# The squares of q and k: made by ACT from the SBUF copy, in two buffers, in place of GpSimd's pass

## The chip, the core and the metric

The kernel runs on one core of a Trainium2 chip, in one launch. The metric is the device time of one execution in microseconds (us). The core's engines are named as in the profile: PE is TensorE's matmul and PEld its weight load, DVE is VectorE, ACT is ScalarE, POOL is GpSimd, SP is SyncE, whose queue issues all DMAs of this kernel.

## The reference

Eight batches of 512 tokens, 128 features each, go through one adaptive-layernorm transformer block. Per batch, cut to what matters:

```
h   = layernorm(x) * (1 + ca) + sa
h   = rmsnorm(h) * norm_w
q, k, v = h @ Wq, h @ Wkv                 # 16 heads of 64 features
q   = q / max(norm(q), 1e-12) * (gq + 1) * 8      # per token and head
k   = k / max(norm(k), 1e-12) * (gk + 1) * 8
sim = tanh(q k^T / 50) * 50 / 8
x   = x + ga * (softmax(sim) v) @ Wo
h   = layernorm(x) * (1 + cb) + sb
x   = x + gb * (routed mixture of 16 experts, 4 per token, + a shared expert)(h)
```

The change is about `norm(q)` and `norm(k)`: the sum of 64 squares for each token and head, of q and of k.

## The kernel before

**Order of the work.** Everything is ordered by hand. Each engine runs its own list of instructions, written as a function `slot(b, h)` for batch b and head h, and the engines meet at semaphores only. `run` (L379) calls the slots for b = -1 to 7 and 16 heads each, then some slots behind the last batch; the program is unrolled. A slot number is s = 16 b + h; slots with b = -1 are the load stage, in which weights are split into two parts and the first batch's projections are made. In one slot an engine works for several heads and tokens at once: the attention of head h, the projection of q and k for the tile of 128 tokens and four heads that is numbered s + 12, the projection of V for tile s + 8, the transposition of q and k for tile s + 5, and, in slots with h = 7 to 15 of batches 1 to 8, one step (tile) of the previous batch's experts.

**A tile of q and k.** PE multiplies it into PSUM bank M6 (the load stage uses M7), 256 columns of q and 256 of k (L732). ACT copies it to `qk` in SBUF (L548). Its squares go to `sq`, a buffer of 128 x 512, and DVE sums them in groups of 64 into `ss` (L1052, in the slot after that of the copy). There are two ways to make the squares. For the first 27 tiles (`SQUARES_ACT`, the slots up to batch 0, head 14) ACT makes them from the PSUM bank right after the copy (L553, counted by `sqa_d`), waiting first for the last reduction, and PE waits for `sqa_d` before it writes that bank again (L723, L749). For the other 101 tiles POOL makes them from `qk` (L431, counted by `sq_d`), again behind the last reduction:

```python
hold(pool, ss_rdy, a)
nc.gpsimd.tensor_tensor(sq[:], qk[:, par, t]..., qk[:, par, t]..., ALU.mult).then_inc(sq_d, 1)
pool.wait_ge(sq_d, a + 1 - SQUARES_ACT)
```

Then POOL multiplies the k half of `qk` in place by the gains `gam` (L435). Once in four slots (h = 0, 4, 8, 12) DVE turns the sums into factors `hn` by Newton steps (`inverse_roots`, L973); at h = 0 and 4 they hold the next batch's layernorm and rmsnorm factors as well. POOL multiplies `qk` by `hn` (L461) and splits it into two fp16 parts `qks` (L466, L470); PE transposes them into M6 (L684) and ACT evacuates that to `QK` (L503). SP swaps the halves of K with two DMAs per group of four tiles (L410, L411).

**POOL's slot**, in order: the square (L431), the gain (L435), `ph`, the fp16 part of the exponentials (L442, waits for ACT's second exponential of the head), at h = 3 and 6 the lower part of `hQ` or of `h2` (L450, L454), then L461, L466, L470.

**ACT's slot**: at even feature tiles the gate's tanh (L607), QK (L503), the second half of the head's exponential (L493), layernorm work at h = 1, 2, 4 and 5 (L512 makes `xh` with the factors `nb1`, L529 with `nb2`), the copy of q and k (L548) and the square (L553), another gate, the first half of the next head's tanh (L484), V's evacuation (L570), the second tanh, at odd heads the evacuation of the transposed heads `OT` (L590), and the first half of the next exponential.

**PE's slot**: gate and up products of the experts into bank M7 (L842), transposes, scores (L648), the q and k projection, the second scores, V's projection (L752, also in M6, after the copy of q and k), the spread of the routing weights (L850), and the product of probabilities and V, `values` (L665 to L667). That product waits for DVE's `pl` of its head and for `O_sb` of the one before.

**DVE's slot**: the gate's two steps (L1109, L1115), the reduction (L1052), the rest of V (L1063, behind ACT's evacuation), routing, `hj` (L1077), `pl`, the remainder of the exponentials over `ph` (L1081), the normalised output `O_sb` (L1094), with the inverse roots ahead of it in their slots.

Of the kernel before, what the change touches and what calls it, by code (L numbers as in the profile page):

```python
# [33 lines left out]
P = 128  # L34
# [4 lines left out]
DH = 64  # L39
# [14 lines left out]
LN_EPS = 1e-5  # L54
RMS_EPS = 1.1920928955078125e-07
NORM_MIN = 1e-12
SQUARES_ACT = HEADS + 11
RING = 2 * GH
UPPER = -4096
ROUTE_SCALE = 2.5  # L60
# [6 lines left out]
def block_kernel(nc, x, wqkv, wo, wg, wu, wd, wr, gq, gk, nw, ebias, cT, wmod, out):  # L67
    ctx = ExitStack()
    with ctx:
        def sb(name, shape, dt=F32):  # L70
            return ctx.enter_context(nc.sbuf_tensor(name, shape, dt))
# [4 lines left out]
        def sem(name):  # L76
            return ctx.enter_context(nc.semaphore(name))
# [41 lines left out]
        ms = sb("ms", [P, NT])  # L119
        ss = sb("ss", [P, 2, NT, 2 * GH])  # L120
        qk = sb("qk", [P, 2, NT, 2, GW])
        sq = sb("sq", [P, 2 * GW])
        qks = sb("qks", [P, 2, 2 * GH, 2, DH], F16)
        QK = sb("QK", [P, 2, RING, SEQ], F16)
        KS = sb("KS", [P, RING, SEQ], F16)
# [61 lines left out]
        def proj_banks(b):  # L187

            return (M7, ACC) if isinstance(b, int) and b < 0 else (M6, M6)
# [149 lines left out]
        hQ_rdy = sem("hQ_rdy")  # L339
        h2_split = sem("h2_split")  # L340
        sqa_d = sem("sqa_d")
        sq_d = sem("sq_d")
        kg_d = sem("kg_d")
        qn_d = sem("qn_d")
        qhi_d = sem("qhi_d")
# [12 lines left out]
        def live(b, h, ahead=0):  # L358

            return not isinstance(b, int) or 0 <= HEADS * b + h + ahead < LAST  # L360

        def act_squares(b):

            return isinstance(b, int) and b < 1

        def batch(b):
            return not isinstance(b, int) or 0 <= b < NB
# [23 lines left out]
        with nc.Block() as block:  # L391
# [25 lines left out]
            def _(pool):  # L417
                def slot(b, h):
                    i, s = h % GH, HEADS * b + h
                    if live(b, h, 11):  # L420

                        par, g, t = ((h + 11) // GH) % 2, (h + 11) % HEADS // GH, (h + 11) % NT
                        a = s + 11
                        hold(pool, qk_ev, a + 1)
                        if first(b, 0) and a == 0:
                            pool.wait_ge(gam_rdy, 1)
                        if act_squares(b):
                            pool.wait_ge(sqa_d, a + 1)
                        else:
                            hold(pool, ss_rdy, a)  # L430
                            nc.gpsimd.tensor_tensor(sq[:], qk[:, par, t].rearrange("p r n -> p (r n)"),  # L431
                                                    qk[:, par, t].rearrange("p r n -> p (r n)"),
                                                    ALU.mult).then_inc(sq_d, 1)
                            pool.wait_ge(sq_d, a + 1 - SQUARES_ACT)
                        nc.gpsimd.tensor_tensor(qk[:, par, t, 1], qk[:, par, t, 1], gam[:, GW * g:GW * g + GW],  # L435
                                                ALU.mult).then_inc(kg_d, 1)
                    if live(b, h):
# [38 lines left out]
            def _(act):  # L476
# [18 lines left out]
                def slot(b, h):  # L495
# [46 lines left out]
                    if live(b, h, 12):  # L542

                        par, a = ((h + 12) // GH) % 2, s + 12
                        act.wait_ge(qk_ps, a + 1)
                        if not isinstance(b, int) or a >= 8:
                            act.wait_ge(qlo_rdy, a - 8 + 1)
                        nc.scalar.activation(qk[:, par, i].rearrange("p r n -> p (r n)"), proj_banks(b)[0][:],  # L548
                                             ACT.Copy).then_inc(qk_ev, 1)
                        if isinstance(b, int) and a < SQUARES_ACT:  # L550
                            if a:
                                act.wait_ge(ss_rdy, a)
                            nc.scalar.activation(sq[:], proj_banks(b)[0][:], ACT.Square).then_inc(sqa_d, 1)  # L553
                    if h == 3 and batch(b + 1):

                        act.wait_ge(hQ_up, b + 2)
# [7 lines left out]
                    if live(b, h, 8):  # L564

                        g, a = (h + 8) % HEADS // GH, s + 8
                        act.wait_ge(v_ps, a + 1)
                        if h == 8:
                            act.wait_ge(rV_rdy, b + 2)
                        nc.scalar.activation(Vh[:, i, GH * g:GH * g + GH, 0:DH],  # L570
                                             proj_banks(b)[1][:, 0:GW].rearrange("p (h d) -> p h d", d=DH), ACT.Copy,
                                             scale=rV[:, i:i + 1]).then_inc(v_ev, 1)
                    if tile == 0:
                        gate(b, tile, 1)
                    tanh(b, h, 1)
# [44 lines left out]
            def _(pe):  # L620
# [49 lines left out]
                def slot(b, h):  # L670
# [19 lines left out]
                    if h == 2 and batch(b + 1):  # L690

                        pe.wait_ge(xh_rdy, NT * (b + 2))
                        if isinstance(b, int) and b == 0:
                            pe.wait_ge(sqa_d, 12)
                        if live(b, h, -3):
                            pe.wait_ge(ot_rdy, PAIRS * b)
                        transpose4(M7, lambda t: xh[:, t, :]).then_inc(xT_ps, 1)
# [17 lines left out]
                    if live(b, h, 12):  # L715

                        g = (h + 12) % HEADS // GH
                        if h == 4:
                            pe.wait_ge(hQ_hi, b + 2)
                            pe.wait_ge(hQ_rdy, b + 2)  # L720
                        if first(b, 0):
                            if live(b, h, 11):
                                pe.wait_ge(sqa_d, s + 12)  # L723
                        elif live(b, h, 5):
                            pe.wait_ge(t_ev, s + 5 + 1)
                        elif live(b, h, 7):
                            pe.wait_ge(v_evac, s + 8)
                        elif live(b, h, 11):
                            pe.wait_ge(qk_ev, s + 12)
                        if isinstance(b, int) and s + 12 in range(0, HEADS, GH):  # L730
                            pe.wait_ge(w_rdy, g + 1 if g < 3 else GROUPS + 2)
                        mm3(proj_banks(b)[0][:], part(hQ, slice(i * P, (i + 1) * P)),  # L732
                            part(wqkv_sb, g, slice(0, 2 * GW))).then_inc(qk_ps, 1)
# [4 lines left out]
                    if live(b, h, 8):  # L738
# [4 lines left out]
                        if first(b, 0):  # L743
                            if live(b, h, 7):
                                pe.wait_ge(v_evac, s + 8)
                        elif live(b, h, 12):
                            pe.wait_ge(qk_ev, s + 13)
                            if isinstance(b, int) and s + 12 < SQUARES_ACT:
                                pe.wait_ge(sqa_d, s + 13)  # L749
                        elif live(b, h, 5):  # L750
                            pe.wait_ge(t_ev, s + 6)
                        mm3(proj_banks(b)[1][:, 0:GW], part(hV, slice(i * P, (i + 1) * P)),  # L752
# [172 lines left out]
            def _(dve):  # L925
# [92 lines left out]
                def slot(b, h):  # L1018
# [26 lines left out]
                    if live(b, h, 11):  # L1045

                        par, t = ((h + 11) // GH) % 2, (h + 11) % NT
                        if act_squares(b):
                            dve.wait_ge(sqa_d, s + 11 + 1)
                        else:  # L1050
                            dve.wait_ge(sq_d, s + 11 + 1 - SQUARES_ACT)
                        V.tensor_reduce(ss[:, par, t, :], sq[:].rearrange("p (h d) -> p h d", d=DH),  # L1052
                                        AX_X, ALU.add).then_inc(ss_rdy, 1)
                    between(b, h, 1)
                    between(b, h, 2)
# [284 lines left out]
```

## Time and profile before

| | |
|---|---|
| median of 3 runs | 1272.75 us (1271.61 to 1275.71) |
| profiled execution, its own time | 1273.69 us |
| its span, first to last instruction | 1271.9 us |
| mean granted TensorE clock | 0.95 of full speed |
| busy PE / PEld / DVE / ACT / POOL | 1019.0 / 721.3 / 923.0 / 888.2 / 1055.6 us |
| load stage, to head 0's first exponential | about 85 us |
| one of batches 2 to 5, from its first exponential to the next batch's | 143.2 to 143.3 us (batch 1: 147.8) |

The span is one execution as the profiler saw it; the time beside it is that execution's own, and the median is over runs without the profiler's view. In the rows, `<-` in a name parts what is written from what is read, `[x <-E n]` says that the engine sat idle for x us and that instruction n on engine E ended that, and L numbers are lines of the kernel.

### The profile page before, as it was taken

To read this page: it belongs to the slowest core of one execution; us is meant where nothing else is said; L and a number is where in the kernel's file an instruction comes from. 1 tells how busy PE (TensorE), PEld (TensorE's weight loads), DVE (VectorE), ACT (ScalarE), POOL (GpSimd) and SP (SyncE) were. 2 spreads that over 40 slices of the span, in tenths; PEclk is the share of its full clock that TensorE was granted. 3 is DMA by queue.
4 is the path that set the end of the run, shared out by engine and by line. 5 is a ranking of instruction groups with operands and counts; after the bars stand their busy time and mean duration, and the time that the engine had idled before them with its cause. 6 is when DMAs were issued, how large, how long until landed. Compare 5 with 4: busy or idle time off the path is not lost. (4 is left out here: it accounts for less than half of the span.)

```text
span 1271.9 us, 27415 instructions
## 1 busy us (share of the span) xinstructions
PE 1019.0 (80%) x10662; PEld 721.3 (57%) x10662; DVE 923.0 (73%) x2029; ACT 888.2 (70%) x1268; POOL 1055.6 (83%) x774
## 2 busy tenths in 40 slices
PE   2467777878898798878898798978898798978767
PEld 2245555556665566556665566656665566655544
DVE  4755566677877878787877878787877877776646
ACT  1368787677778777777778777777778777776511
POOL 2578898899999999999999999999999999993200
PEclk9978898889999999989999999989999999989979
DMA  5001000100010000100010000100010000100000
GB/s 184 0 18 26 18 18 18 34 18 18 2 43 18 18 19 18 44 18 18 2 42 19 19 18 18 43 18 18 2 34 18 18 18 19 34 18 18 1 17 9
DMA packets 19649, 30.16 MB, mean 24 GB/s; under 512 B 2112, under 2 KB 14400, under 8 KB 19392
## 3 DMA queue, kind: packets, MB, share of 16 engines
q1 hardware_dynamic: 19520, 28.40, 8.2%
q8 instruction: 85, 1.39, 0.4%
q14 instruction: 44, 0.36, 0.1%
HBM read 9.52 MB, written 2.10 MB: 9 GB/s over the span
## 5 line engine op out<-in xcount | busy, mean ns | idle before, releaser
L1081 DVE TENSOR_TENSOR pl<-pr,ph 128x2048 f16<-128x2048 f32 x128 | 345.4, 2698 | 14.9 <-POOL ph L442 14.4
L442 POOL TENSOR_SCALAR ph<-pr 128x2048 f16<-128x2048 f32 x128 | 243.3, 1901 | 81.2 <-ACT pr L493 81.2
L493 ACT ACTIVATE pr<-pr 128x1024 f32<-128x1024 f32 x256 | 270.8, 1058 | 0.0
L484 ACT ACTIVATE pr<-S 128x1024 f32<-128x1024 f32 x256 | 261.4, 1024 | 0.4 <-PE S L649 0.4
L665 PE MATMUL O<-Vh,ph 128*128 128x65 f16 x2048 | 214.1, 199 | 4.3 <-DVE O_sb L1094 4.3
L466 POOL TENSOR_SCALAR qks<-qk 128x512 f16<-128x512 f32 x128 | 207.5, 1621 | 11.2
L666 PE MATMUL O<-Vl,ph 128*128 128x64 f16 x2048 | 213.4, 198 | 0.0
L667 PE MATMUL O<-Vh,pl 128*128 128x65 f16 x2048 | 213.2, 199 | 0.0
L648 PE MATMUL S<-QK 128*128 128x512 f16 x512 | 201.9, 394 | 3.5 <-DMA KS<-QK 3.5
L665 PEld LDWEIGHTS O<-Vh,ph 128*128 128x128 f16 x2048 | 195.3, 101 | 9.3 <-issue 4.3
L649 PE MATMUL S<-QK,KS 128*128 128x512 f16 x512 | 199.4, 389 | 0.0
L666 PEld LDWEIGHTS O<-Vl,ph 128*128 128x128 f16 x2048 | 195.3, 102 | 6.4 <-issue 3.1
L470 POOL TENSOR_TENSOR qks<-qk,qks 128x512 f16<-128x512 f32 x128 | 187.8, 1467 | 10.7
L667 PEld LDWEIGHTS O<-Vh,pl 128*128 128x128 f16 x2048 | 195.2, 101 | 0.0
L503 ACT ACTIVATE QK<-M 128x1024 f16<-128x1024 f16 x128 | 131.0, 1023 | 36.6 <-PE M L684 34.5
L431 POOL TENSOR_TENSOR sq<-qk 128x512 f32<-128x512 f32 x101 | 154.2, 1527 | 0.0
L461 POOL TENSOR_TENSOR qk<-qk,hn 128x512 f32<-128x512 f32 x128 | 149.9, 1171 | 4.9 <-DVE hn L999 4.9
L1063 DVE SCALAR_TENSOR_TENSOR Vl<-M,rV,Vh 128x256 f16<-128x256 f32 x120 | 57.7, 481 | 116.0 <-ACT Vh L570 115.2
L1052 DVE TENSOR_REDUCE ss<-sq 128x8 f32<-128x512 f32 x128 | 87.2, 681 | 62.3 <-POOL sq L431 59.5
L625 PE MATMUL M<-wqkv_sb,hQ 128*128 128x512 f32 x128 | 81.1, 633 | 52.8 <-ACT QK L503 28.7
L435 POOL TENSOR_TENSOR qk<-qk,gam 128x256 f32<-128x256 f32 x128 | 100.0, 781 | 26.9 <-ACT sq L553 10.9
L607 ACT ACTIVATE xh<-M 128x256 f32<-128x256 f32 x126 | 48.4, 384 | 93.7 <-PE M L627 89.5
(206 smaller groups left out, 2214.2 us busy)
## 6 DMA issues: line engine op xcount, KB each, us to landing
KS<-QK SPq DMA_DIRECT2D x64, 256.0 KB, 3.7
x_in<-in_x SPq DMA_DIRECT2D x8, 256.0 KB, 3.0
x<-in_x SPq DMA_DIRECT2D x8, 256.0 KB, 3.4
out<-hb SPq DMA_DIRECT2D x8, 256.0 KB, 2.8
pr<-in_wqkv SPq DMA_DIRECT2D x1, 1536.0 KB, 9.1
OT<-in_wg SPq DMA_DIRECT2D x1, 576.0 KB, 11.2
OT<-in_wu SPq DMA_DIRECT2D x1, 576.0 KB, 12.1
wd_sb<-in_wd SPq DMA_DIRECT2D x1, 576.0 KB, 13.0
```

The lines of the kernel that those rows point to most:

```text
L431: nc.gpsimd.tensor_tensor(sq[:], qk[:, par, t].rearrange("p r n -> p (r n)"), qk[:, par, t].rearrange("p r n -> p (r n)"), ALU.mult).then_ ...
L442: nc.gpsimd.tensor_scalar(ph[:, h % 2].rearrange("p a q -> p (a q)"), pr[:, h % 2].rearrange("p a q -> p (a q)"), 1.0, 0.0, ALU.mult, ALU. ...
L466: nc.gpsimd.tensor_scalar(qks[:, (h + 7) % 2, :, 0, :], qk[:, par, t].rearrange("p r (h d) -> p (r h) d", d=DH), 1.0, 0.0, ALU.mult, ALU.a ...
L470: nc.gpsimd.tensor_tensor(qks[:, (h + 7) % 2, :, 1, :], qk[:, par, t].rearrange("p r (h d) -> p (r h) d", d=DH), qks[:, (h + 7) % 2, :, 0, ...
L484: nc.scalar.activation(pr[:, k, 2 * u:2 * u + 2, :], S[u][:], ACT.Tanh, scale=QSCALE * QSCALE / SOFTCLAMP).then_inc(tanh_d, 1)
L493: nc.scalar.activation(half, half, ACT.Exp, scale=SOFTCLAMP * DH ** -0.5).then_inc(exp_d, 1)
L648: mm(S[u][:, a, :], QK[:, 1, r, ks], QK[:, 0, r, :], start=True, stop=False)
L649: last = mm(S[u][:, a, :], KS[:, r, ks], QK[:, 0, r, :], start=False, stop=True)
L665: mm(o, ph[:, k % 2, t, qs], Vh[:, t, k, :], start=(t == 0), stop=False)
L666: mm(o[:, 0:DH], ph[:, k % 2, t, qs], Vl[:, t, k, :], start=False, stop=False)
L667: last = mm(o, pl[:, k % 2, t, qs], Vh[:, t, k, :], start=False, stop=(t == NT - 1))
L1081: V.tensor_tensor(pl[:, h % 2], pr[:, h % 2], ph[:, h % 2], ALU.subtract).then_inc(plo_rdy, 1)
```

## The change

ACT makes the squares of all 128 tiles from `qk` in SBUF. It does so behind V's evacuation and ahead of the second tanh (of the gate, where tile is 0), waits for its own copy and for the reduction of the tile two before, and writes to one of two buffers. POOL's pass, its two waits and the semaphore `sq_d` go. POOL's gain and DVE's reduction wait for `sqa_d` in every slot. PE waits for the copy (`qk_ev`), where it waited for the square.

```diff
@@ -54,7 +54,6 @@
 LN_EPS = 1e-5
 RMS_EPS = 1.1920928955078125e-07
 NORM_MIN = 1e-12
-SQUARES_ACT = HEADS + 11
 RING = 2 * GH
 UPPER = -4096
 ROUTE_SCALE = 2.5
@@ -119,7 +118,7 @@
         ms = sb("ms", [P, NT])
         ss = sb("ss", [P, 2, NT, 2 * GH])
         qk = sb("qk", [P, 2, NT, 2, GW])
-        sq = sb("sq", [P, 2 * GW])
+        sq = sb("sq", [P, 2, 2 * GW])
         qks = sb("qks", [P, 2, 2 * GH, 2, DH], F16)
         QK = sb("QK", [P, 2, RING, SEQ], F16)
         KS = sb("KS", [P, RING, SEQ], F16)
@@ -339,7 +338,6 @@
         hQ_rdy = sem("hQ_rdy")
         h2_split = sem("h2_split")
         sqa_d = sem("sqa_d")
-        sq_d = sem("sq_d")
         kg_d = sem("kg_d")
         qn_d = sem("qn_d")
         qhi_d = sem("qhi_d")
@@ -358,10 +356,6 @@
         def live(b, h, ahead=0):
 
             return not isinstance(b, int) or 0 <= HEADS * b + h + ahead < LAST
-
-        def act_squares(b):
-
-            return isinstance(b, int) and b < 1
 
         def batch(b):
             return not isinstance(b, int) or 0 <= b < NB
@@ -424,14 +418,7 @@
                         hold(pool, qk_ev, a + 1)
                         if first(b, 0) and a == 0:
                             pool.wait_ge(gam_rdy, 1)
-                        if act_squares(b):
-                            pool.wait_ge(sqa_d, a + 1)
-                        else:
-                            hold(pool, ss_rdy, a)
-                            nc.gpsimd.tensor_tensor(sq[:], qk[:, par, t].rearrange("p r n -> p (r n)"),
-                                                    qk[:, par, t].rearrange("p r n -> p (r n)"),
-                                                    ALU.mult).then_inc(sq_d, 1)
-                            pool.wait_ge(sq_d, a + 1 - SQUARES_ACT)
+                        pool.wait_ge(sqa_d, a + 1)
                         nc.gpsimd.tensor_tensor(qk[:, par, t, 1], qk[:, par, t, 1], gam[:, GW * g:GW * g + GW],
                                                 ALU.mult).then_inc(kg_d, 1)
                     if live(b, h):
@@ -547,10 +534,6 @@
                             act.wait_ge(qlo_rdy, a - 8 + 1)
                         nc.scalar.activation(qk[:, par, i].rearrange("p r n -> p (r n)"), proj_banks(b)[0][:],
                                              ACT.Copy).then_inc(qk_ev, 1)
-                        if isinstance(b, int) and a < SQUARES_ACT:
-                            if a:
-                                act.wait_ge(ss_rdy, a)
-                            nc.scalar.activation(sq[:], proj_banks(b)[0][:], ACT.Square).then_inc(sqa_d, 1)
                     if h == 3 and batch(b + 1):
 
                         act.wait_ge(hQ_up, b + 2)
@@ -570,6 +553,14 @@
                         nc.scalar.activation(Vh[:, i, GH * g:GH * g + GH, 0:DH],
                                              proj_banks(b)[1][:, 0:GW].rearrange("p (h d) -> p h d", d=DH), ACT.Copy,
                                              scale=rV[:, i:i + 1]).then_inc(v_ev, 1)
+                    if live(b, h, 12):
+
+                        par, a = ((h + 12) // GH) % 2, s + 12
+                        act.wait_ge(qk_ev, a + 1)
+                        if a >= 2:
+                            act.wait_ge(ss_rdy, a - 1)
+                        nc.scalar.activation(sq[:, a % 2], qk[:, par, i].rearrange("p r n -> p (r n)"),
+                                             ACT.Square).then_inc(sqa_d, 1)
                     if tile == 0:
                         gate(b, tile, 1)
                     tanh(b, h, 1)
@@ -691,7 +682,7 @@
 
                         pe.wait_ge(xh_rdy, NT * (b + 2))
                         if isinstance(b, int) and b == 0:
-                            pe.wait_ge(sqa_d, 12)
+                            pe.wait_ge(qk_ev, 12)
                         if live(b, h, -3):
                             pe.wait_ge(ot_rdy, PAIRS * b)
                         transpose4(M7, lambda t: xh[:, t, :]).then_inc(xT_ps, 1)
@@ -720,7 +711,7 @@
                             pe.wait_ge(hQ_rdy, b + 2)
                         if first(b, 0):
                             if live(b, h, 11):
-                                pe.wait_ge(sqa_d, s + 12)
+                                pe.wait_ge(qk_ev, s + 12)
                         elif live(b, h, 5):
                             pe.wait_ge(t_ev, s + 5 + 1)
                         elif live(b, h, 7):
@@ -745,8 +736,6 @@
                                 pe.wait_ge(v_evac, s + 8)
                         elif live(b, h, 12):
                             pe.wait_ge(qk_ev, s + 13)
-                            if isinstance(b, int) and s + 12 < SQUARES_ACT:
-                                pe.wait_ge(sqa_d, s + 13)
                         elif live(b, h, 5):
                             pe.wait_ge(t_ev, s + 6)
                         mm3(proj_banks(b)[1][:, 0:GW], part(hV, slice(i * P, (i + 1) * P)),
@@ -1045,11 +1034,8 @@
                     if live(b, h, 11):
 
                         par, t = ((h + 11) // GH) % 2, (h + 11) % NT
-                        if act_squares(b):
-                            dve.wait_ge(sqa_d, s + 11 + 1)
-                        else:
-                            dve.wait_ge(sq_d, s + 11 + 1 - SQUARES_ACT)
-                        V.tensor_reduce(ss[:, par, t, :], sq[:].rearrange("p (h d) -> p h d", d=DH),
+                        dve.wait_ge(sqa_d, s + 11 + 1)
+                        V.tensor_reduce(ss[:, par, t, :], sq[:, (s + 11) % 2].rearrange("p (h d) -> p h d", d=DH),
                                         AX_X, ALU.add).then_inc(ss_rdy, 1)
                     between(b, h, 1)
                     between(b, h, 2)
```

## Rows read from the trace of the kernel before

**Rows 1.** The page's first part: busy us (share of the span) and instructions by engine.

```profile
PE 1019.0 (80%) x10662; PEld 721.3 (57%) x10662; DVE 923.0 (73%) x2029; ACT 888.2 (70%) x1268; POOL 1055.6 (83%) x774
```

**Rows 2.** Windows of batch 0 and batch 3: length, then PE, PEld, DVE, ACT, POOL, PEclk, DMA.

```profile
85.00:215.20 130.20, 95.71 (x1120) 66.56 (x1118) 75.52 (x140) 105.62 (x145) 111.60 (x78) 0.91 0.08 19
506.30:649.50 143.20, 122.46 (x1340) 88.08 (x1339) 111.74 (x249) 109.28 (x157) 136.29 (x99) 0.98 0.09 22
```

**Rows 3.** Lines L431 (POOL) and L1081 (DVE): ns min/median/max.

```profile
L431 POOL TENSOR_TENSOR sq<-qk x101: 1032/1041/3097, 219.5 to 1115.9; 128x512 f32<-128x512 f32 x101
L1081 DVE TENSOR_TENSOR pl<-pr,ph x128: 2279/2539/3302, 90.7 to 1208.3; 128x2048 f16<-128x2048 f32 x128
```

**Rows 4.** Timeline of feature slots of batch 3: start us, duration us; ACT, then DVE.

```profile
613.25 0.60 ACT L590 ACTIVATE OT<-M 128x512 f32<-128x512 f32 x1 [1.07 <-PE M L634]
622.15 0.39 ACT L607 ACTIVATE xh<-M 128x256 f32<-128x256 f32 x1 [0.46 <-PE M L627]
...
617.57 0.69 DVE L1052 TENSOR_REDUCE ss<-sq 128x8 f32<-128x512 f32 x1 [1.23 <-POOL sq L431]
618.54 0.42 DVE L1109 SCALAR_TENSOR_TENSOR xh<-xh,M 128x256 f32<-128x256 f32 x1 [0.28 <-ACT xh L607]
```

**Rows 5.** Timeline of head 6 of batch 4, ACT: a copy from SBUF, the next.

```profile
705.80 0.62 ACT L560 ACTIVATE h<-hj 128x512 fp32r<-128x512 f32 x1
706.32 1.02 ACT L484 ACTIVATE pr<-S 128x1024 f32<-128x1024 f32 x1
```

**Rows 6.** Waits in the load stage, 28 to 85 us (total, times, longest); DVE's timeline.

```profile
ACT sq L553 <- DVE ss L1052: 20.2, 6, 6.7
DVE Vl L1063 <- ACT Vh L570: 12.1, 8, 2.7
...
58.50 0.49 DVE L1063 SCALAR_TENSOR_TENSOR Vl<-ACC,rV,Vh 128x256 f16<-128x256 f32 x1 [1.03 <-ACT Vh L570]
67.30 0.48 DVE L1063 SCALAR_TENSOR_TENSOR Vl<-ACC,rV,Vh 128x256 f16<-128x256 f32 x1 [1.75 <-ACT Vh L570]
```

**Rows 7.** Batch 0: ACT's waits for reductions; timeline of its second group, DVE and PE.

```profile
ACT sq L553 <- DVE ss L1052: 11.3, 3, 4.4
...
130.32 0.41 DVE L1094 TENSOR_TENSOR O_sb<-O,rd 128x256 f32<-128x256 f32 x1
...
132.89 0.28 PE L665 MATMUL O<-Vh,ph 128*128 128x65 f16 x1
```

**Rows 8.** Timeline of head 0 of batch 4: POOL, DVE, ACT.

```profile
651.70 1.04 POOL L431 TENSOR_TENSOR sq<-qk 128x512 f32<-128x512 f32 x1
653.52 1.89 POOL L442 TENSOR_SCALAR ph<-pr 128x2048 f16<-128x2048 f32 x1
655.38 1.03 POOL L461 TENSOR_TENSOR qk<-qk,hn 128x512 f32<-128x512 f32 x1
...
655.44 3.12 DVE L1081 TENSOR_TENSOR pl<-pr,ph 128x2048 f16<-128x2048 f32 x1 [0.51 <-POOL ph L442]
...
651.37 1.06 ACT L493 ACTIVATE pr<-pr 128x1024 f32<-128x1024 f32 x1
662.09 1.65 ACT L512 ACTIVATE xh<-x_in,nb,hn 128x128 f32<-128x128 f32 x4 [1.45 <-DVE nb L1002]
```

**Rows 9.** Timeline of heads 3 and 4 of batch 4, DVE.

```profile
684.05 2.98 DVE L1081 TENSOR_TENSOR pl<-pr,ph 128x2048 f16<-128x2048 f32 x1
692.44 3.12 DVE L1081 TENSOR_TENSOR pl<-pr,ph 128x2048 f16<-128x2048 f32 x1
```

**Rows 10.** Heads 6 and 7 of batch 4: timeline of POOL and PE; a window.

```profile
705.99 1.04 POOL L431 TENSOR_TENSOR sq<-qk 128x512 f32<-128x512 f32 x1
709.67 1.26 POOL L454 TENSOR_TENSOR h<-aux,hj 128x512 fp32r<-128x512 f32 x1
...
711.03 0.35 PE L625 MATMUL M<-h,wg_sb 128*128 128x256 f32 x1 [3.00 <-issue]
...
711.40:714.80 3.40, 3.40 (x18) 2.35 (x18) 3.30 (x12) 1.91 (x3) 3.23 (x3) 0.50 0.00 0
```

## The prediction, made before the changed kernel ran

> **What bounds the kernel now.** I read the profile in five steps. First, the busy times: POOL leads with 83% of the span, but PE, DVE and ACT stand between 70% and 80% [rows 1]. Then two stretches: batch 0, whose squares ACT already makes, takes 130.2 us, and batch 3, whose squares POOL makes, takes 143.2 us; in the latter POOL is busy 136.3 us [rows 2]. That looks like a POOL bound, but busy time is not work: a square costs POOL 1041 ns in the median and up to 3097, and the 2.06 us between them are nearly the 2.28 that DVE's split `pl` (L1081) takes at least [rows 3]. Once in each slot a POOL instruction that has started stands still under `pl`, and this is booked as busy. Batch 0 has no mixture of experts behind it, so its 13 us are not the price of the squares either.
>
> Third, the timeline of a feature slot (heads 8 to 15, where the previous batch's experts run). Here the reader should look for who waits for POOL. DVE's reduction waits 1.23 us for POOL's square, but the next thing DVE needs, the gate's tanh, is not there yet: DVE waits 0.28 us more, for ACT [rows 4]. ACT in turn waits for PE (0.46 us before the next gate, 1.07 us before the evacuation of the transposed heads) and PE for DVE's `hb`. So in these slots the ring PE to ACT to DVE to PE over bank M7 is closed, and POOL, nearly full, runs beside it. Fourth and fifth, the load stage, batch 0 and heads 0 to 7, where I do find POOL or the square on the path; they are the terms of the sum.
>
> **The change, part by part.** *Removed:* 101 POOL squares of 1.04 us [rows 3]. *Added:* 101 ACT squares of 128x512 from SBUF. ACT's nearest row, a copy of that size from SBUF, is 0.62 us long, and the next instruction starts 0.52 us after it [rows 5]; I take 0.52, the upper end is 0.62. *Moved:* the 27 squares that ACT made from PSUM, between the copy of q,k and the first tanh, come to stand behind the evacuation of V, and PE no longer waits for them before it overwrites the bank. A second buffer lets a square run while the reduction of the last one is still waiting. No DMA is issued by any moved step; SP's swaps of K wait for the QK evacuations and follow them.
>
> *ACT's 0.52 us.* It stands between the V evacuation and the second tanh, and the first half of the next exponential is queued behind it. In an odd feature slot the 1.07 us wait hides it. In an even one 0.46 us are free [rows 4], so 0.06 us stick out, four times a batch: 0.25 us a batch, 1.5 us over batches 1 to 6. In heads 0 to 7 longer waits cover it, such as ACT's 1.45 us for the layernorm factors in (a) below. If the cover were gone everywhere, it would be 101 x 0.52 = 52 us, the third rival.
>
> *Load stage (to 85 us).* ACT's single buffer chains three engines: the square waits for DVE's reduction (20.2 us in six waits), which sits behind DVE's splitting of the weights; PE's projection waits for the square; and the V evacuation behind the square keeps DVE waiting 12.1 us [rows 6]. DVE splits all the weights here, so I count only its idle time as winnable. Five of its eight waits are 1.03 us and one is 1.75 us, each following a reduction that released a square [rows 6]: 6.9 us that go altogether, as V's evacuation now comes ahead of the square. Of the other 5.2 us I count 2, because no square stands any more between the copy and PE's next projection. **9 us**, from 4 (other chains, such as the swap of K, take over) to 13 (all of its waits).
>
> *Batch 0.* Three times, after a group's inverse roots, ACT's square waits for a reduction, 11.3 us in all [rows 7], and the first tanh, the V projection and the product with V wait behind it. What is late next is the normalised output of the head before: it ends at 130.73, and the product with V began at 132.89 [rows 7]. So 2.1 us come back, not 4.4; three times makes 6 us. An estimated 0.5 us in the first slot and 1 us at the turn to batch 1, as in (a) below, come on top. **7.5 us**, 4 to 9.
>
> *Batches 1 to 6, heads 0 to 7.* (a) Head 0: POOL's square starts at 651.70, and `ph` only at 653.52, while its exponential ended at 652.43; `pl` waits 0.51 us for `ph`, and then for the multiplication that POOL began at 655.38, so it takes 3.12 in place of 2.28 us. The inverse roots, the factors and ACT's `xh` follow `pl` [rows 8]. Without the square POOL can start `ph` at about 652.5, its multiplication ends at 655.5, `pl` at 657.65 in place of 658.57: 0.95 us. (b) Heads 3 and 4: `pl` is lengthened to 2.98 and 3.12 us, and the second layernorm, respectively the roots, hang on its end [rows 9]. Against 2.28 us they can give back 0.70 and 0.84 us, and POOL's lead of one square another 1.04; I take 1.6, from 0.5 to 2.6. (c) Head 6: POOL's square at 705.99 pushes the split of `h2` (L454) to 709.67 to 710.93, and PE's first gate product starts at 711.03 after 3.00 us of idleness. After that PE runs at half the clock, 0.50 for 3.4 us [rows 10]. Two squares fewer, this slot's and the last one's, put L454 2 x 1.04 = 2.1 us earlier, well within the 3.00. I take 2.1, from 1.0 (one square) to 2.5 (with the clock kept at its upper level). The sum is 0.95 + 1.6 + 2.1 - 0.25 = 4.4 us a batch, six times: **26.4 us**; the ends are 0 + 0.5 + 1.0 - 0.25 = 1.25 a batch, 7.5 us, and 0.95 + 2.6 + 2.5 = 6.05 a batch, 36 us.
>
> *Batch 7* still has squares in its first five slots: a third of a batch, **1.5 us**, 0 to 3. The tail has none.
>
> The sum is 9 + 7.5 + 26.4 + 1.5 = 44.4 us, from 15.5 to 61. The profiled execution took 1273.69 us (span 1271.9), 0.9 above the median of 1272.75; 1273.7 - 44.4 = 1229.3, or about **1228** on the median's scale. A measurement of this kernel tells about 0.3%, 4 us, from no change.
>
> **The rivals.** *POOL alone is the bound.* For it: 136.3 of 143.2 us busy. Then every square comes off, 16 x 1.04 = 16.6 us a batch: 6 x 16.6 + 5.2 in batch 7 + 16.5 ahead = 121 us, 1152 us. Against it: the feature slots' ring, and batch 0, which with ACT's squares needs 130.2 us with POOL busy only 111.6. Chance 0.06. This is also what the Trainium skill's page "Perfetto Trace Analysis", section "Identifying the Most-Contended Engine", would give: it takes the engine of highest occupancy for the bottleneck, and counts occupancy as fair for GpSimd. By that rule 1152 us would be the forecast; that 2 of the 3.1 us of a long POOL row are a wait for DVE speaks against it here.
>
> *The ring takes all.* POOL becomes free, but `ph` starts sooner, so POOL's later steps move into `pl`'s way, and the ring of PE, ACT and DVE sets heads 0 to 7 as well. Then the steady batches give only 1 us each: 9 + 7.5 + 6 = 22.5, 1250 us. For it: all four engines are over 109 us busy in 143 [rows 2]. Chance 0.20.
>
> *ACT becomes the bound: slower.* The place is the second tanh and the exponential behind it; the price is 0.52 us a slot. It decides once more than 45.9 / 101 = 0.45 us of each square lies on the path, as the gain before ACT's cost is 45.9 us; with all of it there, and only the load stage and batch 0 to gain, 52.5 - 16.5 = 36 us are lost: 1309 us. For it: the free 0.46 us of the even slots is a little less than the square. Against it: ACT is busy 109.3 of 143.2 us, which leaves 2.1 us a slot. Chance 0.04.
>
> *Nothing changes,* because the reductions that ACT now waits for come later than I think: 0.02, about 1272.
>
> **How the numbers follow.** The forecast has 0.68. Its own ends are 1212 and 1257 (1272.75 less 61 and less 15.5); the second rival lies within, the first and third outside. I give 1208 to 1257. Faster by over 0.3%: 0.68 + 0.20 + 0.06 = 0.94; the same 0.02; slower 0.04.
>
> **What would show it.** Batches 1 to 6 should take about 139 us each, batch 0 some 123 and the load stage some 76. DVE's wait for a square should be gone. The slots of heads 8 to 15 should keep their length while POOL begins to wait for the exponential in most of them. PE's 3.00 us wait at head 7 should fall below 1.5. If batches come under 132 us, POOL was the bound; if feature slots grow by 0.5 us, ACT is; if `pl` stays at 3 us in heads 0, 3 and 4, term (b) was wrong.

## The result and the profile after

The changed kernel takes 1224.18 us (median of 4 runs, 1223.07 to 1225.41), the kernel before 1272.26 beside it: a ratio of 0.9617, 95% interval 0.9597 to 0.9637, or 48 us less. The profiled execution took 1223.07 us, its span is 1221.3.

First the busy times of the page, which answer to [rows 1], then windows of batches 0, 3 and 2, in this order, of the changed kernel (length, PE, PEld, DVE, ACT, POOL, PEclk, DMA share, GB/s), which answer to [rows 2].

```profile
PE 995.4 (81%) x10662; PEld 699.7 (57%) x10662; DVE 899.3 (74%) x2029; ACT 936.6 (77%) x1369; POOL 932.6 (76%) x673
```

```profile
77.60:198.10 120.50, 89.77 (x1114) 62.05 (x1113) 78.73 (x138) 105.97 (x146) 112.42 (x78) 0.96 0.08 21
479.60:617.40 137.80, 119.70 (x1340) 85.58 (x1339) 107.28 (x249) 116.87 (x173) 116.40 (x83) 1.00 0.09 23
340.30:479.60 139.30, 121.36 (x1340) 86.39 (x1339) 107.97 (x249) 116.87 (x173) 116.29 (x83) 0.99 0.09 22
```

POOL lost 123 us of busy time, more than 101 x 1.04, since a POOL instruction that stands under `pl` counts as busy too (the 101 squares alone were booked at 154.2 us). ACT gained 48 us. In a steady batch POOL fell by 20 us, the batch by 4 to 5.5. Here is where the time went: the load stage up to head 0's first exponential, each batch up to the next batch's, batch 7 up to its last exponential, and the rest. All kernels of the study stand in one table (us, worked out from their traces; the first column is the median of the runs).

| kernel | median | load | b0 | b1 | b2 | b3 | b4 | b5 | b6 | b7 | rest |
|---|---|---|---|---|---|---|---|---|---|---|---|
| before | 1272.3 | 84.8 | 130.3 | 147.8 | 143.3 | 143.3 | 143.3 | 143.3 | 142.7 | 125.1 | 67.9 |
| changed | 1224.2 | 77.6 | 120.5 | 142.2 | 139.4 | 137.8 | 139.1 | 139.1 | 137.2 | 120.0 | 68.5 |
| first_27 | 1260.4 | 77.1 | 122.6 | 148.3 | 144.8 | 143.3 | 143.3 | 143.3 | 142.7 | 125.2 | 68.1 |
| last_101 | 1241.9 | 84.5 | 129.3 | 142.3 | 139.6 | 139.2 | 137.8 | 139.4 | 138.5 | 121.2 | 68.7 |
| one_buffer | 1229.3 | 79.8 | 120.9 | 142.9 | 139.5 | 139.1 | 137.8 | 139.1 | 138.5 | 121.0 | 68.8 |
| squares_ahead_27 | 1224.7 | 77.8 | 123.1 | 142.3 | 139.4 | 139.1 | 137.9 | 139.1 | 137.3 | 119.7 | 68.5 |
| pool_dummy_all | 1261.3 | 78.8 | 120.9 | 148.3 | 145.0 | 143.3 | 143.3 | 143.3 | 142.7 | 125.0 | 68.0 |
| dummy_feature_slots | 1224.5 | 77.3 | 120.6 | 142.2 | 139.1 | 137.8 | 139.1 | 137.8 | 138.7 | 119.7 | 68.7 |
| dummy_heads_0_7 | 1264.5 | 75.8 | 122.5 | 149.3 | 146.0 | 144.5 | 145.7 | 144.5 | 142.4 | 123.4 | 68.6 |
| dummy_heads_15_0 | 1232.6 | 78.1 | 120.9 | 142.5 | 139.7 | 140.5 | 139.6 | 139.4 | 142.0 | 121.3 | 68.6 |
| dummy_heads_3_4 | 1236.1 | 78.7 | 120.9 | 144.4 | 141.3 | 139.6 | 139.6 | 141.1 | 139.0 | 122.6 | 68.9 |
| dummy_heads_5_6 | 1238.2 | 78.6 | 121.8 | 144.9 | 140.5 | 140.2 | 140.2 | 140.2 | 140.9 | 121.2 | 68.5 |
| act_twice | 1235.6 | 78.2 | 121.3 | 141.9 | 140.6 | 141.5 | 140.1 | 140.1 | 139.6 | 121.3 | 68.7 |
| h2_split_on_dve | 1224.8 | 77.3 | 122.5 | 141.6 | 138.4 | 139.3 | 139.6 | 139.0 | 137.2 | 118.4 | 68.0 |

The changed kernel's 50.6 us of span split into 7.2 in the load stage, 9.8 in batch 0, 28.9 in batches 1 to 6 and 5.1 in batch 7; the tail is 0.6 longer. Kernels with the same load stage and batch 0 differ by 3 and 2 us in those columns, so these two terms are not known better than that.

Within batch 3 the time from exponential to exponential is 18.53, 15.04, 16.41 and 15.97 us for heads 0-1, 2-3, 4-5 and 6-7, against 19.55, 14.61, 18.65 and 18.65 before; heads 8 to 15 take 71.85 against 71.81. **The whole gain of a batch lies in heads 0 to 7.** There each of batches 2 to 6 gains 5.5 us (65.9 to 66.0 against 71.4 to 71.5); in heads 8 to 15 batches 2, 4 and 5 are 1.3 to 1.5 us longer than before. Three stretches of the timeline of that batch show why: POOL and DVE at heads 0, 3 and 4 with ACT's exponential and `xh`, as in [rows 8, 9]; POOL and PE at head 7, as in [rows 10]; a feature slot, as in [rows 4].

```profile
481.47 1.06 ACT L480 ACTIVATE pr<-pr 128x1024 f32<-128x1024 f32 x1
482.62 1.90 POOL L429 TENSOR_SCALAR ph<-pr 128x2048 f16<-128x2048 f32 x1 [1.08 <-ACT pr L480]
484.48 1.04 POOL L448 TENSOR_TENSOR qk<-qk,hn 128x512 f32<-128x512 f32 x1
484.95 2.72 DVE L1067 TENSOR_TENSOR pl<-pr,ph 128x2048 f16<-128x2048 f32 x1
...
491.19 1.65 ACT L499 ACTIVATE xh<-x_in,nb,hn 128x128 f32<-128x128 f32 x4 [1.03 <-DVE nb L991]
...
513.13 2.28 DVE L1067 TENSOR_TENSOR pl<-pr,ph 128x2048 f16<-128x2048 f32 x1
520.60 2.28 DVE L1067 TENSOR_TENSOR pl<-pr,ph 128x2048 f16<-128x2048 f32 x1
...
534.73 1.27 POOL L441 TENSOR_TENSOR h<-aux,hj 128x512 fp32r<-128x512 f32 x1
...
536.10 0.35 PE L616 MATMUL M<-h,wg_sb 128*128 128x256 f32 x1 [0.77 <-issue]
...
569.23 1.90 POOL L429 TENSOR_SCALAR ph<-pr 128x2048 f16<-128x2048 f32 x1 [4.65 <-ACT pr L480]
570.45 0.42 DVE L1095 SCALAR_TENSOR_TENSOR xh<-xh,M 128x256 f32<-128x256 f32 x1 [1.60 <-ACT xh L598]
571.64 0.62 ACT L562 ACTIVATE sq<-qk 128x512 f32<-128x512 f32 x1
...
576.38 0.68 DVE L1038 TENSOR_REDUCE ss<-sq 128x8 f32<-128x512 f32 x1
```

At head 0 POOL now waits 1.08 us for the exponential, where its square ran before; `pl` takes 2.72 us in place of 3.12, and ends 5.14 us after the exponential in place of 6.13 in [rows 8]. At heads 3 and 4 `pl` is down to 2.28 from 2.98 and 3.12. At head 7 PE waited 0.77 us, not 3.00. In the feature slots DVE's wait for the square is gone, and its wait for ACT's tanh is there instead (1.60 us); POOL waits 4.65 us for the exponential.

### The profile page after: what moved, and what is told of

The parts are those of the page before. It is cut to its first block and busy times, and to the rows that moved or that the text cites. A ratio compares the mean times of both kernels' runs of the same rounds, so it can differ in the third digit from the quotient of the medians.

```text
span 1221.3 us, 27527 instructions
## 1 busy us (share of the span) xinstructions
PE 995.4 (81%) x10662; PEld 699.7 (57%) x10662; DVE 899.3 (74%) x2029; ACT 936.6 (77%) x1369; POOL 932.6 (76%) x673
## 5 line engine op out<-in xcount | busy, mean ns | idle before, releaser
L1067 DVE TENSOR_TENSOR pl<-pr,ph 128x2048 f16<-128x2048 f32 x128 | 328.2, 2564 | 10.2 <-POOL ph L429 10.2
L457 POOL TENSOR_TENSOR qks<-qk,qks 128x512 f16<-128x512 f32 x128 | 218.9, 1710 | 10.7
L656 PE MATMUL O<-Vh,ph 128*128 128x65 f16 x2048 | 203.9, 196 | 10.5 <-DVE O_sb L1080 10.5
L657 PE MATMUL O<-Vl,ph 128*128 128x64 f16 x2048 | 203.4, 194 | 0.0
L658 PE MATMUL O<-Vh,pl 128*128 128x65 f16 x2048 | 203.2, 195 | 0.0
L453 POOL TENSOR_SCALAR qks<-qk 128x512 f16<-128x512 f32 x128 | 171.5, 1340 | 11.2
L422 POOL TENSOR_TENSOR qk<-qk,gam 128x256 f32<-128x256 f32 x128 | 147.3, 1151 | 28.5 <-ACT sq L562 20.3
L448 POOL TENSOR_TENSOR qk<-qk,hn 128x512 f32<-128x512 f32 x128 | 136.5, 1066 | 3.5 <-DVE hn L988 3.5
L535 ACT ACTIVATE qk<-M 128x512 f32<-128x512 f32 x128 | 76.2, 596 | 39.7 <-PE M L618 35.6
L1095 DVE SCALAR_TENSOR_TENSOR xh<-xh,M 128x256 f32<-128x256 f32 x126 | 52.5, 417 | 73.5 <-ACT xh L598 73.1
```

Of the source, the lines that this page charges most:

```text
L453: nc.gpsimd.tensor_scalar(qks[:, (h + 7) % 2, :, 0, :], qk[:, par, t].rearrange("p r (h d) -> p (r h) d", d=DH), 1.0, 0.0, ALU.mult, ALU.a ...
L457: nc.gpsimd.tensor_tensor(qks[:, (h + 7) % 2, :, 1, :], qk[:, par, t].rearrange("p r (h d) -> p (r h) d", d=DH), qks[:, (h + 7) % 2, :, 0, ...
L656: mm(o, ph[:, k % 2, t, qs], Vh[:, t, k, :], start=(t == 0), stop=False)
L657: mm(o[:, 0:DH], ph[:, k % 2, t, qs], Vl[:, t, k, :], start=False, stop=False)
L658: last = mm(o, pl[:, k % 2, t, qs], Vh[:, t, k, :], start=False, stop=(t == NT - 1))
L1067: V.tensor_tensor(pl[:, h % 2], pr[:, h % 2], ph[:, h % 2], ALU.subtract).then_inc(plo_rdy, 1)
```

## The experiments

Edits are shown against the changed kernel, cut to what matters.

**The two halves of the change.** `first_27` keeps POOL's pass from tile 27 on:

```diff
-pool.wait_ge(sqa_d, a + 1)
+if a < SQUARES_ACT: pool.wait_ge(sqa_d, a + 1)
+else: hold(pool, ss_rdy, a); nc.gpsimd.tensor_tensor(sq[:, 0], qk..., qk..., ALU.mult).then_inc(sq_d, 1)
```

> Only the first half of the change: ACT squares the first 27 tiles from the SBUF copy, in two buffers, behind V's evacuation; from tile 27 on POOL makes its pass as before. Theory (the two halves add): the load stage and batch 0 keep what the changed kernel shows there, 7.2 + 9.8 = 17 us, and batches 1 to 7 keep the lengths of the kernel before: 1255 us. Rival (what is won ahead is only a shift that the steady batches would have absorbed, or lose again at the turn): 1265 us or more. Rival (the halves overlap, one alone brings most of the 48.7 us): under 1245 us.

`last_101` is the reverse: the first 27 squares from PSUM, in one buffer, with PE's waits for `sqa_d`, as before.

> Only the second half: the first 27 tiles are squared by ACT from PSUM in one buffer ahead of the first tanh, with PE waiting for them, as before; from tile 27 on ACT squares from SBUF and POOL has no pass. Theory (the halves add): load stage and batch 0 as in the kernel before (84.8 and 130.3 us), batches 1 to 6 some 139 us each, batch 7 five us shorter: 1272 - 31.7 = 1241 us. Rival (the steady batches were helped by the early start alone): over 1255 us.

1260.4 (ratio 0.9904, 0.9888 to 0.992) and 1241.9 us (0.9752, 0.9738 to 0.9767). Against the kernel before, measured beside them, they give 13.0 and 31.5 us, 44.5 of 48. `last_101` came as expected, `first_27` 5 us above. `first_27` wins the load stage and batch 0 in full (15.4 us) and loses 2 of it in batches 1 and 2; from batch 3 on it is the kernel before, to 0.2 us. The halves add, but for some 4 us.

**POOL's time, or DVE's wait for POOL?** The changed kernel with POOL's old pass put back at its old place, into a scratch in fp16 that nobody reads, from tile 27 on:

```diff
+if a >= HEADS + 11:
+    nc.gpsimd.tensor_tensor(sq16[:], qk..., qk..., ALU.mult).then_inc(sqp_d, 1)
+    pool.wait_ge(sqp_d, a + 1 - HEADS - 11)
 pool.wait_ge(sqa_d, a + 1)
```

> The changed kernel, with POOL's pass put back at its old place for the 101 later tiles, into a scratch (f16) that nobody reads: POOL is as occupied as before, but DVE's reduction no longer depends on it and POOL doesn't wait for the reduction. Theory (POOL's time was on the path at heads 0, 3, 4 and 6): batches 1 to 7 go back to some 143 us, less ACT's work, 1224 + 26 to 33 = 1250 to 1257 us, the pl splits of heads 0, 3 and 4 go back to about 3.1 us. Rival (the gain came from DVE no longer waiting for POOL's square, 1.23 us in a feature slot): 1224 to 1230 us.

1261.3 us (0.9903, 0.9881 to 0.9924). The pass's own row and a steady batch of this kernel:

```profile
L424 POOL TENSOR_TENSOR sq<-qk x101: 1032/1042/3092, 203.9 to 1102.5; 128x512 f16<-128x512 f32 x101
```

```profile
492.90:636.20 143.30, 122.33 (x1339) 88.14 (x1338) 111.75 (x249) 117.17 (x173) 136.38 (x99) 0.98 0.09 22
```

The dead pass costs POOL what the square did, 1042 ns, and the batch is back at 143.3 us. So POOL's time brings back the whole length, and the dependence on the square, net of what ACT's new square costs, was worth nothing that shows (heads 0 to 7 take 71.06 us in batch 3 against 71.45 before, heads 8 to 15 72.23 against 71.81). The 1261.3 us lie 4 above the expected range, as batch 7 goes back as well (125.0 us). The same row prices ACT's new work: 117.2 us of ACT in place of 109.3 [rows 2] in a batch of equal length.

**Where is POOL's time on the path?** The same pass, put back only in some slots (the condition is `b >= 1` and a set of heads).

> The changed kernel with POOL's old pass put back, into a scratch nobody reads, in the slots of heads 8 to 15 of batches 1 to 6 alone (48 passes). Put back for all 101 tiles it had cost 37 us, and the steady batches took 143.3 us again. Theory (in the feature slots POOL runs beside the ring of PE, ACT and DVE): at most 0.5 us a batch, 1224 to 1228 us. Rival (POOL's occupancy counts the same everywhere): 37 x 48/101 = 17.6 us, 1242 us.

> The same pass put back in heads 0 to 7 of batches 1 to 7 alone (53 passes). Theory (POOL is on the path at heads 0, 3, 4 and 6): nearly all of the 37 us, 1254 to 1261 us, batches 1 to 6 some 143 us. Rival (the same everywhere): 37 x 53/101 = 19.4 us, 1244 us.

1224.5 us (0.9617, 0.9593 to 0.9641) and 1264.5 us (0.9929, 0.9905 to 0.9953). Batch 3 of the first:

```profile
479.10:616.90 137.80, 119.73 (x1340) 85.59 (x1339) 107.50 (x249) 116.97 (x174) 128.07 (x91) 1.00 0.09 23
```

POOL is busy 128.1 us in place of 116.4, and the batch is not longer: 48 passes in feature slots cost nothing. The 53 in heads 0 to 7 cost all of it, 40 us, 3 more than all 101 passes; in batch 3 PE's granted clock is 0.96 there and 0.98 with all passes, which goes with it, but what brings that about is open. How late POOL is shows in the time from the end of a head's exponential to the start of `ph` (median of batches 2 to 6, us, heads 0 to 15):

```
before              1.07 1.52 0.09 0.92 3.89 1.96 2.60 2.48 1.82 0.98 0.09 1.36 1.09 2.27 0.09 1.37
changed             0.09 0.09 0.09 0.09 1.62 0.86 0.38 2.00 0.09 0.09 0.09 0.25 0.09 0.25 0.09 0.27
pool_dummy_all      1.07 2.08 0.09 0.92 3.45 1.97 2.60 2.38 2.14 0.99 0.09 1.35 1.08 2.26 0.09 1.37
dummy_feature_slots 0.09 0.09 0.09 0.09 1.64 0.86 0.38 2.01 1.07 0.28 0.09 1.36 1.08 2.27 0.09 1.37
dummy_heads_0_7     0.13 1.16 0.09 0.92 3.45 3.04 3.02 3.24 1.16 0.09 0.09 0.25 0.09 0.25 0.09 0.27
```

With the passes in the feature slots POOL is as late in heads 11 to 15 as before, and the batch does not get longer. In heads 4 to 7 it collects, to between 2 and 3.9 us, and there it is paid.

Then the three terms of the prediction one by one:

> The same pass put back in the slots of heads 15 and 0 of batches 1 to 7 alone (13 passes). Theory, term (a) of the prediction: POOL reaches head 0's ph and multiplication late, 0.95 us a batch, 6 us in all: 1230 us, with the slots of heads 0 and 1 at 19.5 us together in place of 18.5. That needs both passes: with the pass in heads 8 to 15 alone and in heads 0 to 7 alone those two slots kept 18.5 us. Rival (the lateness at head 0 has to be collected over more feature slots, so POOL is in time again): 1224 to 1226 us.

> The changed kernel with POOL's old pass put back, into a scratch nobody reads, in the slots of heads 3 and 4 of batches 1 to 7 alone (14 passes). Theory, term (b) of the prediction: the pl splits of heads 3 and 4 grow and POOL comes one pass later, 1.6 us a batch, some 10 to 11 us: 1234 to 1235 us, with the slots of heads 4 and 5 (16.4 us together) at 17.8 to 18.1 as with the pass in all of heads 0 to 7. Rival (that growth was lateness collected from head 0 on): 1224 to 1227 us.

> The same pass put back in the slots of heads 5 and 6 of batches 1 to 6 alone (12 passes of 1.04 us). Theory, term (c) of the prediction: POOL reaches the split of h2 2 x 1.04 us later and PE's first gate product with it, 2.1 us a batch, 12.6 us: 1237 us, with PE's clock at half in head 7 again. Rival (POOL's lateness is collected over heads 3 to 6, and two passes alone are caught up in its waits): 1224 to 1229 us.

*Heads 15 and 0:* 1232.6 us (0.9679, 0.9659 to 0.9699). Heads 0-1 take 19.55 us in batches 2, 4 and 5, as expected, 1.0 more than in the changed kernel. On top come new stretches at half clock (a granted clock of about 0.5, the level of 1.2 GHz), such as this window at heads 4 and 5 of batch 4:

```profile
663.70:666.70 3.00, 3.00 (x34) 2.76 (x32) 2.83 (x7) 2.03 (x4) 2.83 (x3) 0.53 0.00 0
```

*Heads 3 and 4:* 1236.1 us (0.9712, 0.9698 to 0.9727). In batch 3, at full clock throughout, heads 4-5 take 17.76 us in place of 16.41 and heads 6-7 16.38 in place of 15.97: 1.8 a batch. `pl` of heads 3 and 4 is as in [rows 9]:

```profile
518.89 2.98 DVE L1074 TENSOR_TENSOR pl<-pr,ph 128x2048 f16<-128x2048 f32 x1
527.29 3.12 DVE L1074 TENSOR_TENSOR pl<-pr,ph 128x2048 f16<-128x2048 f32 x1
```

*Heads 5 and 6:* 1238.2 us (0.9725, 0.9703 to 0.9748). Head 7 takes 11.65 us in place of 9.29, 2.35 a batch. The split of `h2`, PE's wait and the slower clock behind it are back, as in [rows 10]; the first two lines are of the timeline, the third a window:

```profile
543.11 1.26 POOL L448 TENSOR_TENSOR h<-aux,hj 128x512 fp32r<-128x512 f32 x1
...
544.47 0.35 PE L623 MATMUL M<-h,wg_sb 128*128 128x256 f32 x1 [3.02 <-issue]
```

```profile
544.00:547.40 3.40, 2.93 (x17) 2.31 (x18) 3.33 (x5) 1.02 (x2) 3.40 (x2) 0.61 0.02 5
```

The three terms are 1.0 + 1.8 + 2.35 = 5.15 us a batch, of the 5.5 between 143.3 and 137.8. The first two were read at full clock (1.00 over heads 0-1 of batch 4, and over all of batch 3); only the third has a stretch at half clock in it.

**ACT's cover.** The changed kernel with every later square made twice:

```diff
+if a >= HEADS + 11:
+    nc.scalar.activation(sq16[:], qk..., ACT.Square)
 nc.scalar.activation(sq[:, a % 2], qk..., ACT.Square).then_inc(sqa_d, 1)
```

> The changed kernel, with ACT making each of the 101 later squares twice (the first into a scratch that nobody reads): another 101 x 0.52 = 52 us of work on ACT. Theory (ACT has cover: 2 us of waits in a slot): the second one sticks out in the four even feature slots of a batch alone, by the whole 0.52 us, 6 x 2.1 = 12.5 us: 1230 to 1240 us. Rival (ACT is the bound now): 1270 to 1276 us. Rival (the ring has room everywhere): 1224 to 1227 us.

1235.6 us (0.9696, 0.967 to 0.9722), 11 us for 101 squares. The size is as expected, the place is not: pairs of feature slots keep their length (16.16 us for heads 10-11 of batch 4, 16.20 in the changed kernel), as an even slot's delay is taken back in the odd one. In that batch heads 2-3 are 0.6 longer and heads 8-9 0.5, and head 13 is 1.3 us longer in five batches of six, where the changed kernel has that in three (the last section shows what it is).

**What gave the load stage and batch 0.** One buffer, with the square behind V's evacuation; and two buffers, with the square back ahead of the first tanh for the first 27 tiles:

```diff
-    if a >= 2: act.wait_ge(ss_rdy, a - 1)
-    nc.scalar.activation(sq[:, a % 2], ...)
+    if a >= 1: act.wait_ge(ss_rdy, a)
+    nc.scalar.activation(sq[:], ...)
```

> The changed kernel with one buffer for the squares: a square waits for the reduction of the tile before it. Theory: in steady slots that reduction is done long before, so batches 1 to 7 stay; in batch 0 the second tanh now stands behind the three late reductions in place of the first, which gives back 1 to 2 us each, and the load stage up to 3: 1227 to 1233 us. Rival (the second buffer is idle, the place behind V does it all): 1224 us within 2. Rival (the second buffer carries the early gain): 1224 + 14 to 17 = 1238 to 1241 us.

> The changed kernel, but for the first 27 tiles the square stands at its place of before, between the copy of q and k and the first tanh; it still reads SBUF and has two buffers, and PE does not wait for it. Theory (its place behind V's evacuation gives 7 of the early 17 us): load stage 3 to 7 us longer, batch 0 1 to 2 us, 1229 to 1233 us. Rival (the second buffer and PE's freedom do it, the place does nothing): 1224 to 1226 us.

1229.3 us (0.9654, 0.9638 to 0.967) and 1224.7 us (0.9622, 0.9608 to 0.9637). Waits in the load stage, 28 to 78 us (total, times, longest): of the changed kernel, of the one with one buffer (28 to 80 us, as its load stage ends at 79.8), and of the one with the square ahead.

```profile
PE ACC L616 <- DVE Vl L1049: 11.6, 4, 6.7
...
DVE Vl L1049 <- ACT Vh L553: 6.1, 3, 3.5
```

```profile
ACT sq L562 <- DVE ss L1038: 18.8, 7, 6.6
...
PE ACC L616 <- DVE Vl L1049: 11.0, 4, 6.1
...
DVE Vl L1049 <- ACT Vh L553: 7.2, 3, 4.2
```

```profile
PE ACC L624 <- DVE Vl L1057: 11.3, 4, 6.0
...
ACT sq L550 <- DVE ss L1046: 7.5, 3, 5.0
DVE Vl L1057 <- ACT Vh L561: 6.8, 3, 3.7
```

Neither the second buffer nor the place is needed for most of the gain. With one buffer ACT waits 18.8 us for reductions, almost the 20.2 of [rows 6], but V has already gone ahead; with the square ahead, two buffers cut that wait to 7.5. The load stage took 79.8 and 77.8 us against 84.8. What both share with the changed kernel is that the square reads SBUF and that PE no longer waits for it, and in all three PE waits for `Vl` next, 11 to 12 us. No run takes these two alone, with one buffer and the square ahead, so whether they would have been enough stays open. The theory of `squares_ahead_27` (1229 to 1233 us) missed, and the time of its rival came, though batch 0 is 123.1 us there, 0.5 more than in any kernel with the changed kernel's batch 0. `one_buffer` came out in its range, but not at the place that was expected: batch 0 is only 0.4 us longer, 2.2 us lie in the load stage, and the rest is mostly in batches 1, 6 and 7; batches 2 to 5 come in the same two lengths as in the changed kernel, 137.8 and about 139.1, in another order. Both lengths occur with two buffers as well, as the last section shows.

**Is POOL still what heads 0 to 7 wait for?** The lower half of `h2` on DVE:

```diff
-pool.wait_ge(h2_up, b)
-nc.gpsimd.tensor_tensor(h2[1][:], h2T[:], up2, ALU.subtract).then_inc(h2_split, 1)
+dve.wait_ge(h2_up, b)
+V.tensor_tensor(h2[1][:], h2T[:], up2, ALU.subtract).then_inc(h2_split, 1)
```

> The changed kernel, with the lower half of h2's split (h2 less its upper part) made by DVE right behind the upper part, in place of POOL's 1.27 us pass at head 6. Theory (POOL's queue is still what head 6 waits for): POOL is 1.27 us earlier, DVE 0.65 us later, 0.5 to 1.2 us less a batch, 1217 to 1221 us. Rival (DVE's new 0.65 us stands in the path of the routing, and the ring sets head 7 now): 1224 to 1229 us.

1224.8 us (0.9634, 0.9614 to 0.9654): no gain, the rival's time. Head 7 is 0.1 us shorter, head 8 0.5 longer, and head 9 takes back 0.4 in half of the batches. Counted from head 6's first exponential, PE's first gate product starts 0.9 us earlier and no longer waits; PE then waits for ACT's `QK` instead, 1.16 us in place of 0.25, and goes on at the same time as before, to 0.1 us (timelines of PE in batch 3, of this kernel and of the changed one):

```profile
538.73 0.50 PE L612 MATMUL M<-wqkv_sb,hQ 128*128 128x512 f32 x1 [1.16 <-ACT QK L486]
```

```profile
538.62 0.50 PE L616 MATMUL M<-wqkv_sb,hQ 128*128 128x512 f32 x1 [0.25 <-ACT QK L490]
```

So at this place POOL is the limit no more. No kernel of the study beats the changed one.

## Why the prediction was right, and where it was not

*Batches 1 to 6* were forecast at 26.4 us and gave 28.9, and two misses partly cancel in that: heads 0 to 7 gave 5.5 us a batch, 33 in all, and new stretches at half clock in head 13 of three batches took back some 4. The three terms held: (a) 1.0 for 0.95, (b) 1.8 for 1.6, (c) 2.35 for 2.1. In (a) the end of `pl` comes as early as forecast, though `pl` itself is 2.72 us long and not 2.28. That `pl` falls from 2.98 and 3.12 to 2.28 is the 0.70 + 0.84 of term (b) to the hundredth. The Trainium skill's "SBUF — State Buffer", "Who interferes with whom", says that a DVE instruction with two SBUF inputs contends with a GpSimd instruction that reads SBUF. The traces agree: `pl`, which has two, takes 2.28 us where POOL's multiplication has ended as it starts (head 3 of the changed kernel), 2.72 where 0.57 us of that are left (head 0), and 3.12 where 0.97 are left [rows 8]. The terms as measured leave 0.35 of the 5.5 us open. PE's clock is a candidate, not shown: the step of (c) left the half clock to the upper end, but a batch before has two such stretches (the one of [rows 10], and another from 690.9 to 694.3 us; a batch's mean is 0.98), the changed kernel none or one. Of the three terms only (c) can hold some of PE's clock, as (a) and (b) were measured at full clock; how much it holds was not separated.

*ACT's 0.25 us a batch* was wrong in kind. Not 0.06 us but the whole 0.52 sticks out of an even slot (6.88 to 7.40 us at head 10 of batch 3), and the odd slot behind it gives all of it back (9.30 to 8.79); even a second square costs the feature pairs nothing. The prediction's own sign of an ACT bound, feature slots longer by 0.5 us, thus came true in every even slot and meant nothing: the sign should have been put on the pair.

*The load stage* was forecast at 9 us and gave 7.2, and 6.0 to 9.0 over the kernels with the same load stage. The 6.9 us that were to go "altogether" nearly did: of V's eight waits the five of 1.03 us are gone, and that of 1.75 is 0.63. The term that missed is the 2 us counted of the other 5.2: these two waits, the first and the last, were 2.50 and 2.68 us and are 1.93 and 3.52. DVE's timeline before, and after with one of the five behind the first line:

```profile
42.94 0.48 DVE L1063 SCALAR_TENSOR_TENSOR Vl<-ACC,rV,Vh 128x256 f16<-128x256 f32 x1 [2.50 <-ACT Vh L570]
84.06 0.48 DVE L1063 SCALAR_TENSOR_TENSOR Vl<-ACC,rV,Vh 128x256 f16<-128x256 f32 x1 [2.68 <-ACT Vh L570]
```

```profile
40.46 0.48 DVE L1049 SCALAR_TENSOR_TENSOR Vl<-ACC,rV,Vh 128x256 f16<-128x256 f32 x1 [1.93 <-ACT Vh L553]
48.94 0.47 DVE L1049 SCALAR_TENSOR_TENSOR Vl<-ACC,rV,Vh 128x256 f16<-128x256 f32 x1
61.66 0.48 DVE L1049 SCALAR_TENSOR_TENSOR Vl<-ACC,rV,Vh 128x256 f16<-128x256 f32 x1 [0.63 <-ACT Vh L553]
76.31 0.48 DVE L1049 SCALAR_TENSOR_TENSOR Vl<-ACC,rV,Vh 128x256 f16<-128x256 f32 x1 [3.52 <-ACT Vh L553]
```

The reason that was given, V's new place, was not needed: with the square ahead of V and two buffers the five waits are gone too.

*Batch 0 and the turn* were forecast at 7.5 and gave 9.8 (7.7 to 9.8 over the kernels with the same batch 0). Slot 5, slots 8 and 9, and slot 13 gave 1.8, 3.3 and 2.6 us against three times 2.1 (1.5, 3.3 and 1.1 in `first_27`, whose batch 0 is the same but for its last slot), and DVE's `O_sb` is what is late next, as forecast: PE waits for it three times.

```profile
PE O L656 <- DVE O_sb L1080: 8.5, 3, 3.8
```

Gains of 0.4 to 0.8 us each in slots 1, 2, 3 and 11 were not in the sum. With the square ahead of the first tanh again, slot 2 loses its 0.8, while 3 and 11 keep theirs.

*Batch 7* was mis-sized most: 1.5 forecast as a third of a batch, 5.1 measured. The terms sit at heads 0 to 4, so nearly all of (a) and (b) should have been counted, 2.55 us. With the passes at heads 3 and 4 batch 7 takes 122.6 us, against 119.7 to 121.2 in the kernels that have the changed kernel's batch 7, which bears this out for (b). The other 2.5 us were not separated; PE's mean granted clock over batch 7 is 0.95 before and 0.99 after, which goes with them.

In sum 44.4 us were forecast; the spans differ by 50.6, the medians by 48: 1.8 too much in the load stage, 2.3, 2.5 and 3.6 too little in the three other terms, and a tail that grew by 0.6. That the sum comes so near is in part luck, as these misses and those within batches 1 to 6 have both signs.

*The rivals.* POOL as the bound was nearly right for heads 0 to 7, where 53 passes of 1.04 us, 55 us in all, cost 40, and wrong for 8 to 15, where 11.7 us more of POOL a batch cost nothing. That is why a batch gave some 5 us and not 16.6. POOL is the engine that the Trainium skill's "Perfetto Trace Analysis", "Identifying the Most-Contended Engine", would name as the bottleneck by its occupancy; the measurement decides, and it differs by stage. The ring that takes all, and ACT as the bound, fell with `dummy_heads_0_7` and `act_twice`.

## What to carry to other kernels

Price an engine's work by the stage in which somebody waits for it: the same 1.04 us on POOL was worth nothing in eight slots and all of the steady batches' gain in the other eight. A dead pass put back at the old place, in chosen slots, tells occupancy from dependence in one run. And in a batch that ends early, count the terms by the heads that it still has, not as a share of its length. A single slot can grow without the batch growing, so a sign belongs on the pair of slots.

## What the runs showed of the hardware

The half clock is not settled by PE's wait alone. At the same place of two batches of the changed kernel PE has waited 2.36 and 2.38 us for `hb` (timeline); behind the first the granted clock is 0.52 and the slot takes 12.7 us, behind the second 1.00 and 11.4 (windows).

```profile
456.36 0.39 PE L616 MATMUL M<-h,wg_sb 128*128 128x256 f32 x1 [2.36 <-DVE hb L1101]
...
595.48 0.38 PE L616 MATMUL M<-h,wg_sb 128*128 128x256 f32 x1 [2.38 <-DVE hb L1101]
```

```profile
457.20:460.20 3.00, 3.00 (x16) 1.80 (x15) 0.88 (x3) 1.85 (x4) 1.39 (x2) 0.52 0.00 0
596.50:599.50 3.00, 2.84 (x56) 2.28 (x55) 2.11 (x5) 3.00 (x5) 1.85 (x3) 1.00 0.01 3
```

Each such stretch costs 1.3 us here; which batches get one changes from kernel to kernel, and is the reason why batches of one kernel come in two lengths, 137.8 and 139.1 us. What decides between the two stayed open.
